# Layer tails of a graph network in groups of unequal size, and its last norm joined with the pass over the attention rows

## The edit

The tails of the first three layers take their blocks in nine groups of 2, 5, 7, 7, 7, 7, 7, 5 and 2. The last layer's `finish` is gone, and `attention_rows` does its work in the same seven groups: relu and statistics; the scaling by mean and deviation on ScalarE; on VectorE the product with gamma and the addition of x, to which GpSimd has added beta; the second statistics; the second norm on ScalarE. The turned rows go straight to `t.yT`, which now lies in the other half of the region and is what the product with the 16 columns reads. x has four buffers, the rows three. GpSimd's scatters come in order behind its additions.

```diff
+PARTS = (2, 5, 7, 7, 7, 7, 7, 5, 2)
...
-def group_statistics(v, ch, src, s, var_ready):
-
-    for j in range(GRP):
+def group_statistics(v, ch, src, s, var_ready, n=GRP):
+
+    for j in range(n):
         last = v.bn_stats(s.st[:, j, :], src[:, j, :])
     ch.link(last)
-    for j in range(GRP):
+    for j in range(n):
         last = v.bn_aggr(s.mv[:, j, :], s.st[:, j, :])
     ch.link(last)
-    v.tensor_scalar(s.var[:, :], s.mv[:, :, 1], EPS, None, ALU.add).then_inc(var_ready, 1)
-
...
+        NT = len(PARTS)
+        IN_HALF = (NT - NT // 2, NT // 2)
+        blocks_of = lambda i: range(sum(PARTS[:i]), sum(PARTS[:i + 1]))
+        span = lambda i: slice(sum(PARTS[:i]), sum(PARTS[:i + 1]))
         table_in = two("table_in")
         s = statistics_tensors(nc, c, "g_")
...
             def store(l, i):
-                act.wait_ge(made, SET + l * NG + i + 1)
+                act.wait_ge(made, SET + l * NT + i + 1)
                 if i > 1:
                     act.wait_ge(table_in[i % 2], 16 * (l * IN_HALF[i % 2] + i // 2))
-                    act.wait_ge(sums_set, SET + l * NG + i - 1)
-                for j in range(GRP):
-                    b = i * GRP + j
+                    act.wait_ge(sums_set, SET + l * NT + i - 1)
+                for j, b in enumerate(blocks_of(i)):
                     last = nc.scalar.activation(rows[:, i % 2, j, :], half(4, j), ACT.Copy, scale=t.dinv[:, b:b + 1])
                 last.then_inc(table_rows, 1)
...
             def turn(l, i):
-                g = l * NG + i
+                g = l * NT + i
                 pe.wait_ge(norm_ready, SET + g + 1)
                 pe.wait_ge(turned_sb, SET + g)
                 for k in range(DC):
-                    for j in range(GRP):
+                    for j in range(PARTS[i]):
                         last = nc.tensor.transpose(pair(k)[:, j * P:(j + 1) * P], z[:, i % 2, j, k * P:(k + 1) * P], t.ident_f[:, :])
...
             def multiply(l, i):
-                g = l * NG + i
+                g = l * NT + i
                 pe.wait_ge(wl_in, 16 * (l + 1))
                 pe.wait_ge(turned_sb, SET + g + 1)
                 pe.wait_ge(table_rows, SET + g)
-                for j in range(GRP):
+                for j in range(PARTS[i]):
                     for k in range(DC):
                         last = nc.tensor.matmul(half(4, j), hT[:, i % 2, k, j * P:(j + 1) * P], wl[:, k, :], start=(k == 0), stop=(k == DC - 1))
                 last.then_inc(made, 1)
...
             def normalise(l, i):
-                g = l * NG + i
+                g = l * NT + i
                 ve.wait_ge(relu_done, SET + g + 1)
-                group_statistics(v, ch, z[:, i % 2, :, :], s, var_ready)
+                group_statistics(v, ch, z[:, i % 2, :, :], s, var_ready, PARTS[i])
                 if i > 2:
                     start_sums(l, i - 3)
-                group_inverse(ve, v, ch, s, std_ready, g)
-                for j in range(GRP):
+                group_inverse(ve, v, ch, s, std_ready, g, PARTS[i])
+                for j in range(PARTS[i]):
                     zj = z[:, i % 2, j, :]
                     last = v.tensor_scalar(zj, zj, s.mv[:, j, 0:1], s.rstd[:, j:j + 1], ALU.subtract, ALU.mult)
                 last.then_inc(norm_ready, 1)
...
-                ve.wait_ge(table_rows, SET + l * NG + i + 1)
-                group = slice(i * GRP, (i + 1) * GRP)
-                v.tensor_tensor(msg[:, group, :], rows[:, i % 2, :, :], t.degree[:, group].unsqueeze(2).to_broadcast([P, GRP, D]),
+                ve.wait_ge(table_rows, SET + l * NT + i + 1)
+                group, n = span(i), PARTS[i]
+                v.tensor_tensor(msg[:, group, :], rows[:, i % 2, 0:n, :], t.degree[:, group].unsqueeze(2).to_broadcast([P, n, D]),
                                 ALU.mult).then_inc(sums_set, 1)
...
-            def finish(i):
-                g = (LAYERS - 1) * NG + i
-                zi = z[:, i % 2, :, :]
-                ve.wait_ge(relu_done, SET + g + 1)
-                group_statistics(v, ch, zi, s, var_ready)
-                group_inverse(ve, v, ch, s, std_ready, g)
-                for j in range(GRP):
-                    last = v.scalar_tensor_tensor(zi[:, j, :], zi[:, j, :], s.mv[:, j, 0:1], gam[:, :], ALU.subtract, ALU.mult)
-                ch.link(last)
-                for j in range(GRP):
-                    last = v.scalar_tensor_tensor(t.h[:, i * GRP + j, :], zi[:, j, :], s.rstd[:, j:j + 1], bet[:, :], ALU.mult, ALU.add)
-                last.then_inc(relu_used, 1)
...
+def attention_rows(nc, t, second, x, gamma, beta, W_gat, att_src, att_dst, x1, table, slots, W1, W2):
+
+    HELD, AHEAD = 3, 4
     with ExitStack() as c:
         sb = lambda n, s, d=F32: c.enter_context(nc.sbuf_tensor("a_" + n, s, d))
         sem = semaphores(nc, c, "a_")
...
+        xg = sb("xg", [P, AHEAD, GRP, D])
+        z = sb("z", [P, HELD, GRP, D])
+        gam = sb("gam", [P, D])
+        bet = sb("bet", [P, D])
         w = sb("w", [P, DC, HE])
         att = sb("att", [P, 2, HE])
...
         prod = sb("prod", [P, 2, GRP, HE])
...
+        shift = sb("shift", [P, 2, GRP])
+        s = [statistics_tensors(nc, c, f"a_{k}") for k in range(2)]
         ps = c.enter_context(nc.psum_tensor("a_ps", [P, 8, 512], F32))
...
+        pair = lambda k: ps[:, 2 * k:2 * k + 2, :].rearrange("p a b -> p (a b)")[:, 0:GRP * P]
+        experts_in, slots_out, affine_in, weights_in = (sem(n) for n in ("weights_in_experts", "slots_out", "weights_in_affine", "weights_in"))
+        x_in = [sem(f"x_in{k}") for k in range(AHEAD)]
+        x1_out = [sem(f"x1_out{k}") for k in range(AHEAD)]
+        (relu_done, scaled, x_ready, x1_ready, dv, norm_ready, turned, turned_sb, made, rows_made, table_out, split_step) = (
+            sem(n) for n in ("relu_done", "scaled", "x_ready", "x1_ready", "dv", "norm_ready", "turned", "turned_sb", "made",
+                             "rows_made", "table_out", "split_step"))
+        var_ready, std_ready, inverse_ready = ([sem(f"{n}{k}") for k in range(2)] for n in ("var_ready", "std_ready", "inverse_ready"))
         nc.all_engine_barrier()
         block = c.enter_context(nc.Block())
 
...
+        group = lambda i: slice(i * GRP, (i + 1) * GRP)
+        blocks = lambda a, i: a.rearrange("(b p) d -> p b d", p=P)[:, group(i), :]
+        wide = lambda a: a[:, :].unsqueeze(1).to_broadcast([P, GRP, D])
 
         @block.sync
         def _(sp):
+            load = lambda i: sp.dma_start(xg[:, i % AHEAD, :, :], blocks(x, i)).then_inc(x_in[i % AHEAD], 16)
+            sp.dma_start(gam[:, :], gamma[LAYERS - 1:LAYERS, :].to_broadcast([P, D])).then_inc(affine_in, 16)
+            sp.dma_start(bet[:, :], beta[LAYERS - 1:LAYERS, :].to_broadcast([P, D])).then_inc(affine_in, 16)
+            load(0)
+            load(1)
             sp.dma_start(w[:, :, :], W_gat.rearrange("(c p) d -> p c d", p=P)).then_inc(weights_in, 16)
             sp.dma_start(att[:, 0, :], att_src.rearrange("(o a) b -> o (a b)", o=1).to_broadcast([P, HE])).then_inc(weights_in, 16)
             sp.dma_start(att[:, 1, :], att_dst.rearrange("(o a) b -> o (a b)", o=1).to_broadcast([P, HE])).then_inc(weights_in, 16)
...
+            load(2)
+            load(3)
             w1, w2, _ = expert_weights(second[:, NB * D:])
             sp.dma_start(w1[:, :, :, :].rearrange("p e c h -> p (e c) h"), W1.rearrange("e (c p) h -> p (e c) h", p=P)).then_inc(experts_in, 16)
             sp.dma_start(w2[:, :, :, :].rearrange("p e m d -> p (e m) d"), W2.rearrange("e (m p) d -> p (e m) d", p=P)).then_inc(experts_in, 16)
             for i in range(NG):
                 sp.wait_ge(x1_ready, SET + i + 1)
...
+                sp.dma_start(blocks(x1, i), xg[:, i % AHEAD, :, :]).then_inc(x1_out[i % AHEAD], 16)
+                if 1 <= i and i + 3 < NG:
+                    sp.wait_ge(x1_out[(i - 1) % AHEAD], 16)
+                    sp.wait_ge(norm_ready, SET + i)
+                    load(i + 3)
+                if i > 1:
+                    sp.wait_ge(rows_made, SET + i - 1)
+                    sp.dma_start(blocks(table, i - 2), t.rows[:, group(i - 2), :]).then_inc(table_out, 16)
+            for i in range(NG - 2, NG):
+                sp.wait_ge(rows_made, SET + i + 1)
+                sp.dma_start(blocks(table, i), t.rows[:, group(i), :]).then_inc(table_out, 16)
             sp.wait_ge(experts_in, 32)
...
+            for k in range(AHEAD):
+                sp.wait_ge(x1_out[k], 16 * len(range(k, NG, AHEAD)))
             sp.wait_ge(table_out, 16 * NG)
 
         @block.gpsimd
         def _(gp):
...
+            def add_beta(i):
+                gp.wait_ge(x_in[i % AHEAD], 16 * (i // AHEAD + 1))
+                xi = xg[:, i % AHEAD, :, :]
+                gp.tensor_tensor(xi, xi, wide(bet), ALU.add).then_inc(x_ready, 1)
+
+            def scatter(i):
                 gp.wait_ge(rows_made, SET + i + 1)
                 for b in range(i * GRP, (i + 1) * GRP):
```

(202 more changed lines are left out.)

69 lines of the change are left out of this document (21 added, 48 removed).

## The computation

```python
def _L0_gnn_ref(x, rows, cols, W_in, b_in, Wl, bl, Wg, bg, gamma, beta):
    ...
    h = x @ W_in + b_in
    for l in range(Wl.shape[0]):          # 4 layers
        h_scaled = h * dinv
        msg = jax.ops.segment_sum(h_scaled[cols], rows, num_segments=n) * dinv
        global_ctx = jnp.mean(h, axis=0) @ Wg[l] + bg[l]
        z = jax.nn.relu((h + msg) @ Wl[l] + bl[l] + global_ctx)
        mu = jnp.mean(z, axis=-1, keepdims=True)
        var = jnp.var(z, axis=-1, keepdims=True)
        h = (z - mu) * jax.lax.rsqrt(var + EPS) * gamma[l] + beta[l]
    return h
...
def _forward(x, edge_index, W_gat, att_src, att_dst, ...):
    h = (x_flat @ W_gat).reshape(M, HEADS, NUM_EXPERTS)
    a_src = (h * att_src).sum(-1)
    a_dst = (h * att_dst).sum(-1)
    ...
x = x + _L0_gnn_ref(_layernorm(x, axis=-1), src, dst, ...)
x = x + _L0_ffn_ref(_layernorm(x, axis=-1)[None], ...)[0]
```

## Where the time went without the edit

| what | value |
|---|---|
| time, median of three runs (lowest, highest) | 6467.07 us (6453.12, 6470.36) |
| the profiled execution's own time, its span | 6450.45 us, 6448.8 us |
| busy over the span: PE, DVE, ACT, POOL | 55%, 42%, 31%, 64% |
| tail of layer 1: last sum, first gather of layer 2 | at 2619.9 us, at 2710.4 us |
| last layer: last sum, end of `finish` | at 4760.1 us, at 4833.1 us |
| first addition of x in `attention_rows`, last attention rows | at 4842.2 us, at 4928.1 us |
| first gather of the experts' part | at 4948.7 us |
| seven blocks: relu on ACT (L1052); norm on DVE (L1354) | 2.90 us; 2.35 us |
| seven blocks, 14 transposes on PE (L1408); seven scatters on POOL (L1335), start to start | 3.24 us; 9.0 us |

### One profiled run, no edit

One profiled execution on the slowest core, in us unless ns is written; L12 is line 12 of the kernel. 1 busy time (PEld: TensorE's weight loads), 2 busy tenths in 40 slices (PEclk: granted clock), 3 DMA queues, 4 the chain that ended last, 5 costly groups with the idle time before them and its releaser, 6 DMA issues. The chain is left out here.

```text
span 6448.8 us, 79469 instructions
## 1 busy us (share of the span) xinstructions
PE 3526.4 (55%) x11172; PEld 2651.4 (41%) x11173; DVE 2721.6 (42%) x6813; ACT 2015.7 (31%) x4828; POOL 4113.1 (64%) x4336
## 2 busy tenths in 40 slices
PE   5212655566565565565666566655534666666520
PEld 3211444445444444444444454444424444444310
DVE  9894343335433333533333443333364222222226
ACT  6002333334333333433333343333332111111100
POOL 0015777777677777277777647777735777777771
PEclk9556778877777777877777777778766888888755
DMA  1003333333333333233333333333314122222244
GB/s 55 0 25 111 107 107 107 107 107 100 108 107 107 107 107 107 81 107 107 107 107 107 87 98 107 107 107 107 107 48 130 37 43 43 43 43 43 43 110 155
DMA packets 332423, 570.54 MB, mean 88 GB/s; under 512 B 90580, under 2 KB 225160, under 8 KB 332024
## 3 DMA queue, kind: packets, MB, share of 16 engines
q0 software_dynamic: 187328, 424.81, 24.6%
q1 hardware_dynamic: 144824, 143.22, 6.8%
HBM read 487.06 MB, written 80.66 MB: 88 GB/s over the span
## 5 line engine op out<-in xcount | busy, mean ns | idle before, releaser
L1014 POOL DMA_INDIRECT region<-gnn_table,gnn_idx x3088 | 2924.5, 947 | 1225.1 <-issue 976.8
L1127 PE MATMUL g_ps<-region,g_hot 128*128 x6656 | 2319.9, 525 | 1571.0 <-SPq L991 1534.3
L1127 PEld LDWEIGHTS g_ps<-region,g_hot 128*128 128x128 f32 x6656 | 1785.8, 275 | 2105.2 <-issue 1726.5
L1194 DVE TENSOR_TENSOR region<-region,g_ps 128x256 f32 x3328 | 1399.9, 421 | 2367.2 <-PE g_ps L1127 1915.2
L1025 ACT ACTIVATE g_away<-iota_f,gnn_node 128x128 f32<-128x128 f32 x3328 | 1017.2, 388 | 2407.2 <-PE g_ps L1127 2394.2
L1518 POOL DMA_INDIRECT x_got<-gat_table,gat_idx x1024 | 977.9, 955 | 312.1 <-issue 312.1
L1579 PE MATMUL x_ps<-region 128*128 128x448 f32 x896 | 412.0, 620 | 382.5 <-ACT region L1629 377.1
L1031 ACT ACTIVATE g_hot<-g_away 128x1024 f32<-128x1024 f32 x416 | 439.6, 1057 | 13.1
L1579 PEld LDWEIGHTS x_ps<-region 128*128 128x128 f32 x896 | 195.0, 221 | 586.5 <-ACT region L1629 396.8
L1682 DVE TENSOR_TENSOR x_e<-x_got,x_adst 128x128 f32<-128x128 f32 x32 | 9.8, 305 | 952.9 <-DMA x_got<-gat_table,gat_idx 952.9
L1591 PE MATMUL x_ps<-region 128*128 128x256 f32 x1568 | 344.5, 380 | 25.0 <-DVE region L1712 25.0
(11 more groups left out here) (352 smaller groups left out, 2036.3 us busy)
## 6 DMA issues: line engine op xcount, KB each, us to landing
region<-gnn_table SPq DMA_DIRECT2D x6144, 1.0 KB
region<-gnn_table,gnn_idx POOLq DMA_INDIRECT x3088
gnn_table<-region SPq DMA_DIRECT2D x28, 896.0 KB, 4.6
y<-region SPq DMA_DIRECT2D x28, 896.0 KB, 4.2
region<-y SPq DMA_DIRECT2D x28, 896.0 KB, 11.7
x_got<-gat_table,gat_idx POOLq DMA_INDIRECT x1024, 2.4
res<-x_run SPq DMA_DIRECT2D x32, 384.0 KB, 2.7
region<-in_x SPq DMA_DIRECT2D x7, 896.0 KB, 9.8
```

Of the source, the lines that this page charges most:

```text
L1014: gp.indirect_dma_start(out=got[:, n % GOT_RING, :], out_offset=None, in_=table, in_offset=bass.IndirectOffsetOnAxis(ap=t.gnn_idx[:, n:n + ...
L1127: last = nc.tensor.matmul(half(4 * k, j), hot[:, k, j, :], got[:, bass.ds(slot[j], 1), :].rearrange("p a b -> p (a b)"), start=True, stop= ...
L1194: ins = v.tensor_tensor(m, m, half(4 * k, j), ALU.add)
```

## A guess before measuring

The prediction took tails bound by a multiplication-and-copy chain, and mainly VectorE's two passes behind the last layer; savings of 6 and about 26 us gave 6435 us against 6467, likely 6412 to 6456.

## On the chip

The kernel needs nearly the same time, 0.39% less.

The changed kernel takes 6443.34 us against 6467.34 us, the medians of six runs each: 24.0 us or 0.37% less. The ratio is 0.9961 with a 95% interval of 0.995 to 0.9972, and the time lies in the range given, 8 us above the value. The profiled execution took 6427.86 us, the lowest of the six; before, it took 6450.45 us, also under its median.

A forecast was written before the change was run, and what follows sets the result against it.

The forecast's parts named there:

- 32 us in all: Whole kernel: the total saving forecast, about 26 us behind the last layer and 6 us in the three tails.
- 26 of them from this pass: Behind the last layer: joining the two VectorE passes saves about 26 us of the 188.6 us before the first expert gather.
- from the last sum to the second group's first statistics: Behind the last layer: the time ahead of the six group periods, put at 17 us without working.
- six steps from group to group: Merged pass: six group periods of 15.8 us each, 95 us together.
- from there to the end of the last scatter: End of the merged pass: 40 us behind the six periods, with three groups' scatters queuing on GpSimd.
- the landing of the scatters and the barrier: After the merged pass, before the first expert gather: 11 us of landing and barrier.
- The estimated step of 15.8 us: Merged pass, per group: VectorE's reduced work plus waiting for ScalarE's scaling (about 2.9 us) and a little for ScalarE's order.
- the 13 us of VectorE work in a group: Merged pass: VectorE work falls from 18.8 us to about 13 us per group, by cheaper products and ScalarE taking the norm.
- strongest way to no gain: Merged pass: ScalarE's chain and GpSimd's beta additions stretch the period to 20 us; small groups cost fixed overhead; then 6460 us.
- three groups' scatters would queue at the end: End of the merged pass: three groups' scatters, 9 us each, queue on GpSimd within the last 40 us.
- 2 us a tail, 6 in all: Ends of the three tails: a smaller last table write and copy save about 2 us per tail, 6 us in all.
- the filling: Start of each tail: hardly gains, as the third group's seven blocks still pass statistics, norm and turn before their product.

## Looking back

### Why the prediction was right, and where its terms were off

**The main cause.** The kernel is 24.0 us faster (6443.3 against 6467.3 us) because VectorE's two passes over 49 blocks behind the last layer have become one. With this part alone, the tails left in seven equal groups, the kernel took 6444.9 us against 6466.9. With the unequal tails alone it took 6461.9, which the runs do not tell from no change. From the last sum to the experts' first gather 168.4 us pass instead of 188.6, and VectorE is busy for 103.3 us in it instead of 133.0: two passes of 2.86 us, each with two operations on every element, and a norm of 2.35 us per group are gone from it, for a product of 2.02 us. The 9.1 us in which VectorE stood between the two passes, for the barrier and the load of x, are gone with them; no run separates this from the work.

**The merged pass.** The prediction forecast 32 us in all, 26 of them from this pass, and the pass brought 20.2. The steps of its sum, forecast and measured: from the last sum to the second group's first statistics 17 and 13.9 us; six steps from group to group 95 and 103.9; from there to the end of the last scatter 40 and 39.5; the landing of the scatters and the barrier 11 and 11.1. The estimated step of 15.8 us was nearly right where nothing disturbs it (16.0 us, second and third steps), and so were the 13 us of VectorE work in a group: with no additions on GpSimd VectorE was busy for 91.6 us in the stretch, 13.1 a group.

The term that was mis-sized is the six steps: the sum had no price for GpSimd's additions of beta. Such an addition takes 3.98 us alone. It holds VectorE's sum with two SBUF inputs and a small instruction behind the statistics, and it is held by VectorE's product and sum. With the additions left out (so that x lacks beta), the six steps took 95.9 us and the whole stretch 159.7 instead of 168.4; the first step fell from 21.1 to 15.0 with the same transfers beside it, so that late transfers are not its cause. That is 8.0 of the 8.9 us missed. The start came out 3.1 us shorter than forecast; the prediction had given no working for it, so that it was luck that this hid a part of the miss. The prediction did name GpSimd's additions, together with ScalarE's chain, in its strongest way to no gain, at 4 us a step; on the mean the additions cost 1.3. With beta added by VectorE instead, 2.02 us more work a group, the steps were 17.06 us and the stretch 166.7.

The Trainium skill, page "SBUF — State Buffer", section "Who interferes with whom", says that a VectorE instruction with two SBUF inputs contends with a GpSimd instruction that reads SBUF, and that the port pair they share is an exclusive lock. By that rule, the trace agrees: VectorE's sum with two inputs took 5.66 us instead of 2.02 and ended 1.9 us after GpSimd's third addition, while the statistics, with one input, kept their 2.38 us beside the same GpSimd instruction.

**The late steps.** The prediction took all steps as equal. Without any addition on GpSimd the fourth and fifth still took 16.95 us: the product with 16 columns stands in TensorE's program ahead of the next group's transpositions, it waits for the rows of the group before, and the transpositions wait behind its 6.13 us and start 1.0 us after their input is ready. This cost 1 us in each of these two steps; the prediction had not named it.

**The scatters.** That three groups' scatters would queue at the end was right: the rows of the fifth group were ready at 4887.2 us, the last scatter ended at 4915.1, and between two of these 21 scatters GpSimd never stood for longer than 0.9 us.

**The tails.** The prediction gave 2 us a tail, 6 in all, from the smaller last copy and table write at the end alone; the three tails lost 5.2 us. That the filling, the small groups at the start, gains nothing was right: the product of the eighth block starts 29.2 us after the last sum with equal groups and 29.5 with small ones, and with small groups only at the start the tails took 90.6 to 91.4 us, no less than the 90.4 to 90.6 of before. With small groups only at the end they took 89.0 to 89.5. The gain lies between the last scaled copy, which hands the last rows to the table write, and the first gather. Before, for layer 1 (timeline):

```profile
2702.77 2.66 ACT L1076 ACTIVATE region<-g_ps,dinv 128x256 f32<-128x256 f32 x7 [8.15 <-PE g_ps L1147]
...
2710.37 0.94 POOL L1014 DMA_INDIRECT region<-gnn_table,gnn_idx  x1 [103.77 <-DMA gnn_table<-region]
```

After:

```profile
2696.18 6.24 PE L1138 MATMUL g_ps<-region 128*128 128x256 f32 x20 [2.40 <-ACT region L1072]
...
2706.54 0.84 ACT L1072 ACTIVATE region<-g_ps,dinv 128x256 f32<-128x256 f32 x2 [2.15 <-PE g_ps L1138]
...
2709.80 1.16 POOL L1015 DMA_INDIRECT region<-gnn_table,gnn_idx  x1 [102.76 <-DMA gnn_table<-region]
```

From the end of the last copy to the first gather 4.9 us pass with seven blocks in the last table write and 2.4 with two. The copy itself ends 0.8 us later after the last sum (86.3 against 85.5 us): 0.3 of it stood already at the product of the eighth block, and the rest comes in the last seven blocks, where two products and copies stand in place of one. The difference is the 1.7 us. Over the three tails the wait behind the last copy fell from between 4.4 and 4.9 us to 2.4; with small groups only at the end it was 2.9 to 3.2, and that difference is not explained.

### What to carry to other kernels

Two passes over the same data on the engine that bounds them were worth joining here, but the joined step is a ring through several engines, and each instruction given to another engine needs its own price, above all on GpSimd beside VectorE. Smaller groups at the end of this pipeline shortened the wait for the last transfer; at its start they gained nothing, since the next groups are as large as before and pass the same engines. Where one run differs from the next by more than the effect, the stretches of the trace decide.

### What was not expected of the hardware

In some pairs of instructions VectorE and GpSimd hold each other for as long as the other runs. Not only VectorE's sum with two SBUF inputs was held, but also an instruction over 7 elements per partition with one input: 3.09 us instead of 0.17, until GpSimd's addition ended at 4856.03. GpSimd's addition was held in turn, 5.80 and 5.74 us instead of 3.98, beside VectorE's product and sum. And GpSimd's indirect DMA was held beside the same two (4845.83 to 4849.92 us):

```profile
4846.88 1.82 POOL L1328 DMA_INDIRECT slots<-rows,start_slot  x1 [0.30 <-issue]
4849.00 1.75 POOL L1328 DMA_INDIRECT slots<-rows,start_slot  x1 [0.31 <-issue]
4851.06 0.97 POOL L1328 DMA_INDIRECT slots<-rows,start_slot  x1 [0.30 <-issue]
```

A scatter took 1.75 to 1.82 us instead of 0.97. In the kernel without additions on GpSimd two scatters of a group took 1.81 and 1.75 us as well. With beta added by VectorE, which makes three passes with two inputs in a row, three scatters of a group took 1.81, 1.76 and 1.75 us. So it is VectorE's passes that held them.
